# A causal mask of exponents made by GpSimd's selection of zero, with other constants and a later load in the order of work

**Profiler page.** One profiled execution on the slowest core, in us unless ns is written; L12 is line 12 of the kernel. 1 busy time (PEld: TensorE's weight loads), 2 busy tenths in 40 slices (PEclk: granted clock), 3 DMA queues, 4 the chain that ended last, 5 costly groups with the idle time before them and its releaser, 6 DMA issues.

```text
span 1231.2 us, 29283 instructions
## 1 busy us (share of the span) xinstructions
PE 997.6 (81%) x10327; PEld 751.0 (61%) x10327; DVE 824.8 (67%) x3027; ACT 552.6 (45%) x1083; POOL 520.9 (42%) x527
## 2 busy tenths in 40 slices
PE   5658769966697979987867669997787598898998
PEld 4547657755465757765544447774554367676776
DVE  5586547765476848877878558657888766525574
ACT  2214333642354655554545424564544534464533
POOL 2546666760161441241464523535377320217440
PEclk9769888997888989997989879998987899998999
DMA  8647696678656397823613786796621787675774
GB/s 202 205 149 216 192 261 182 189 205 228 167 166 148 106 245 170 196 92 64 134 41 112 191 218 166 214 251 161 145 61 56 170 246 182 179 205 151 230 206 136
DMA packets 159157, 210.38 MB, mean 171 GB/s; under 512 B 22532, under 2 KB 120068, under 8 KB 157956
## 3 DMA queue, kind: packets, MB, share of 16 engines
q1 hardware_dynamic: 144164, 178.08, 55.2%
q0 software_dynamic: 14848, 30.44, 8.6%
HBM read 142.37 MB, written 72.35 MB: 174 GB/s over the span
## 4 chain that ended last, share of the span: by engine, by line
PE 36%; DMA 14%; SPq 14%; DVE 13%; issue 12%; POOL 6%; ACT 4%; ACTq 0%; POOLq 0%; DVEq 0%
PE tile_ps L1327 8%; PE tile_ps L1319 7%; DMA xs_sb<-xs 6%; PE o_ps L1421 5%; DMA ys<-y_sb 4%; POOL xs L808 4%; DVE mx_raw L1222 3%; PE score_ps L1381 3%; POOL yg L822 2%; PE score_ps L1327 2%; PE score_ps L1282 2%; SPq L754 2%; ACT hid L855 2%; PE score_ps L1406 2%; SPq L700 2%
## 5 line engine op out<-in xcount | busy, mean ns | idle before, releaser
L808 POOL DMA_INDIRECT xs<-xn_r,slots x232 | 228.4, 984 | 268.9 <-DVE slots L1076 204.9
L822 POOL DMA_INDIRECT yg<-ys,y_slots x232 | 224.2, 966 | 189.1 <-DVE y_slots L1138 69.3
L1222 DVE TENSOR_REDUCE mx_raw<-score_ps 128x6 f32<-128x768 f32 x256 | 244.1, 954 | 61.3 <-PE score_ps L1282 59.5
L864 ACT ACTIVATE prob<-score_ps 128x768 f32<-128x768 f32 x256 | 207.6, 811 | 151.4 <-PE score_ps L1282 146.7
L855 ACT ACTIVATE hid<-tile_ps,wt 128x256 f32<-128x256 f32 x340 | 142.7, 471 | 211.8 <-PE tile_ps L1319 209.5
L1327 PE MATMUL tile_ps<-wt,hid 128*128 128x128 f32 x1360 | 198.4, 292 | 12.4 <-ACT hid L855 10.4
L1327 PEld LDWEIGHTS tile_ps<-wt,hid 128*128 128x128 f32 x1360 | 174.4, 200 | 31.7 <-ACT hid L855 23.3
L1319 PE MATMUL tile_ps<-xf,wt 128*128 128x256 f32 x584 | 163.5, 406 | 1.2 <-ACT xf L845 1.1
L1148 DVE TENSOR_TENSOR y_sb<-tile_ps,wt 128x256 f32<-128x256 f32 x170 | 71.8, 422 | 121.9 <-PE tile_ps L1327 102.2
L1381 PE MATMUL score_ps<-k_st,q_st 52*128 52x128 bf16 (+1 forms) x1024 | 91.6, 260 | 32.1 <-DVE mx_raw L1222 21.4
L1302 PE MATMUL tile_ps<-id_f,xs_sb 128*128 128x128 f32 x292 | 62.2, 304 | 68.2 <-DMA xs_sb<-xs 46.0
(11 more groups left out here) (144 smaller groups left out, 1501.0 us busy)
## 6 DMA issues: line engine op xcount, KB each, us to landing
wt<-wall_dram SPq DMA_DIRECT2D x206, 321.0 KB
xs_sb<-xs SPq DMA_DIRECT2D x158, 128.0 KB
ys<-y_sb SPq DMA_DIRECT2D x158, 128.0 KB
q_st<-zq SPq DMA_DIRECT2D x32, 384.0 KB
k_st<-zk SPq DMA_DIRECT2D x32, 384.0 KB
xs<-zeros_dram SPq DMA_DIRECT2D x54, 128.0 KB, 2.6
zq<-q_part SPq DMA_DIRECT2D x16, 384.0 KB
zk<-k_part SPq DMA_DIRECT2D x16, 384.0 KB
```

The costliest lines, as they stand in the source:

```text
L808: nc.gpsimd.indirect_dma_start(out=xs[g], out_offset=bass.IndirectOffsetOnAxis(ap=slots[:, n % R_BUFS, a * TT + tt:a * TT + tt + 1], axis= ...
L822: nc.gpsimd.indirect_dma_start(out=yg[:, n % 2, a, tt, :], out_offset=None, in_=ys[g], in_offset=bass.IndirectOffsetOnAxis(ap=y_slots[:, n ...
L864: nc.scalar.activation(prob[:, h:h + 2, b, :, :].rearrange("p h s n -> p h (s n)"), score_ps[:, 2:4, 0:3 * P], ACT.Exp).then_inc(exp_done, 1)
L1222: nc.vector.tensor_reduce(out=mx_raw[:, b, pair, :, :], in_=score_ps[:, 0:2, 0:3 * P].rearrange("p a (s n) -> p a s n", n=P), op=ALU.max, ...
```

**Starting point.**

| what | before |
|---|---|
| time, median of 3 runs | 1233.86 us (1231.26 to 1237.69) |
| the profiled execution's own time, and its span | 1232.97 us, 1231.2 us |
| busy: PE, PEld, DVE, ACT, POOL | 81%, 61%, 67%, 45%, 42% of the span |
| mean granted TensorE clock | 0.902 |
| chain that ended last, by engine | PE 36%, DMA 14%, SPq 14%, DVE 13%, issue 12%, POOL 6%, ACT 4% |
| mask matmuls of the exponents (L1282, `fexp_sb`) | 1024, 73.6 us in all |
| exponents (L864) | 256, 207.6 us in all |

**Task.**

```python
scores = jnp.einsum('bhid,bhjd->bhij', Q, K) / jnp.sqrt(jnp.float32(hd))
t = jnp.arange(T)
delta = t[:, None] - t[None, :]
causal_mask = delta < 0
decay = jnp.where(causal_mask, 0.0, -delta.astype(jnp.float32) ** ALPHA)
scores = jnp.where(causal_mask, -jnp.inf, scores) + decay
attn = jax.nn.softmax(scores, axis=-1)
out = jnp.einsum('bhij,bhjd->bhid', attn, V)
...
x = x + 0.5 * _L0_ffn_ref(_layernorm(x, axis=-1), ...)
x = x + _L0_attn_ref(_layernorm(x, axis=-1), ...)
x = x + 0.5 * _L0_ffn_ref(_layernorm(x, axis=-1), ...)
```

**Modification.** The masks of the exponents are no longer added by matmuls. Behind each beat of exponents a new step, `cut`, on GpSimd selects zero for the entries above the diagonal in the two 128x128 diagonal blocks of each of the two heads, and the product with V waits for `cut` and no longer for the exponents. The constant `fine_exp` and its load go. In the schedule most of TensorE's durations are smaller, the engines are free from other times than 0, the due times are other ones, the clearing of the idle rows of `xs` (`load_idle`) has a place of its own in the order and no longer stands ahead of it, and the loads of x from chunk 8 on and of the constant rows are put behind scatters of the first wave in the order.

```diff
-    "transpose_x": (("pe", 0.75), ("act", 0.65)), "split_x": (("dve", 1.15),),
+    "transpose_x": (("pe", 0.7), ("act", 0.65)), "split_x": (("dve", 1.15),),
...
-    "post_max": (("sp", 3.3), ("dma", 2.2)), "score_exp": (("pe", 0.62), ("act", 0.82)), "pv": (("pe", 1.55),),
+    "post_max": (("sp", 3.3), ("dma", 2.2)), "score_exp": (("pe", 0.32), ("act", 0.82)), "pv": (("pe", 1.44),),
+    "cut": (("pool", 0.9),), "take_pv": (("act", 0.6),), "normalise": (("pe", 0.6), ("dve", 0.55)), "transpose_o": (("pe", 0.6), ("act", 0.65)),
...
-DUE = {"prepare": 22.9, "route_1": 124.5, "next_1": 0.0, "route_2": 0.9, "tiles_1": 42.1, "tiles_2": 43.9, "gather_1": 0.0, "gather_2": 108.0, "maxima": 53.1}
-REACH, SLACK = 0.25, 0.05
+DUE = {"prepare": 78.9, "route_1": 202.6, "next_1": 5.8, "route_2": 0.0, "tiles_1": 16.7, "tiles_2": 20.8, "gather_1": 53.4, "gather_2": 203.9, "maxima": 33.4}
+REACH, SLACK = 0.25, 0.02
...
-    ended, free = {}, {e: 0.0 for e in ("pe", "dve", "act", "pool", "sp")}
+    ended, free = {}, {"pe": 9.6, "dve": 5.0, "act": 5.0, "pool": 4.0, "sp": 7.5}
...
+        if kind == "load_x" and s[1] >= 8:
+            need.append((("scatter", 1, 2, TT - 1), "pool"))
+        elif kind == "load_rows":
+            need.append((("scatter", 1, 1, TT - 1), "pool"))
...
+        elif kind == "cut":
+            c, u = s[1:]
+            need.append((("score_exp", c, u), "act"))
+            need.append((("cut", c, u - 1), "pool") if u else (("cut", c - 1, BEATS - 1), "pool") if c else None)
...
-            for g in range(NG):
-                sp.dma_start(xs[g][E * STRIDE[g]:ROWS[g], :], zeros[:, :]).then_inc(idle_cleared, 16)
...
+                if s[0] == "load_idle":
+                    for g in range(NG):
+                        sp.dma_start(xs[g][E * STRIDE[g]:ROWS[g], :], zeros[:, :]).then_inc(idle_cleared, 16)
...
+                if s[0] == "cut":
+                    c, u = s[1:]
+                    first, b = 2 * (u // 2) % 8, u % 2
+                    pool.wait_ge(exp_done, BEATS * c + u + 1)
+                    for h in (first, first + 1):
+                        diagonal = prob[:, h, b, 0:3:2, :]
+                        last = nc.gpsimd.affine_select(diagonal, diagonal, [[0, 2], [1, P]], ALU.is_ge, 0.0, base=0,
+                                                       channel_multiplier=-1)
+                    last.then_inc(cut, 1)
...
-                            mm(score_ps[:, 2 + a, cols], k[rows, pair, j0:j0 + P], q[rows, pair, j0:(b + 1) * T],
-                               start=j == 0, stop=False)
-                    for a in range(2):
-                        last = hide(score_ps[:, 2 + a, 0:3 * P], a, fexp_sb)
+                            last = mm(score_ps[:, 2 + a, cols], k[rows, pair, j0:j0 + P],
+                                      q[rows, pair, j0:(b + 1) * T], start=j == 0, stop=j == 1)
                     last.then_inc(exp_filled, 1)
...
-                    pe.wait_ge(exp_done, BEATS * c + 4 * g + 4)
+                    pe.wait_ge(cut, BEATS * c + 4 * g + 4)
```

More of the change, by code:

```diff
@@ L64 @@
 PARTS = {
-    "load_x": (("sp", 0.6), ("dma", 5.0)), "load_rest": (("sp", 1.8), ("dma", 4.0)), "load_rows": (("sp", 2.4), ("dma", 7.0)),
+    "load_idle": (("sp", 3.8), ("dma", 4.0)), "load_x": (("sp", 0.6), ("dma", 5.0)), "load_rest": (("sp", 1.8), ("dma", 4.0)), "load_rows": (("sp", 2.4), ("dma", 7.0)),
     "ln_stats": (("dve", 2.0),), "ln_rstd": (("pool", 1.05),), "ln_apply": (("dve", 1.4),), "seed": (("pool", 1.3),),
-    "transpose_x": (("pe", 0.75), ("act", 0.65)), "split_x": (("dve", 1.15),),
@@ L68 @@
-    "route": (("pe", 1.0), ("dve", 0.2)), "gate": (("dve", 2.5), ("act", 0.25)), "gate_end": (("dve", 0.8),),
-    "prefix": (("pe", 0.4), ("dve", 1.2)), "scatter": (("pool", 2.55), ("dma", 2.2)),
+    "transpose_x": (("pe", 0.7), ("act", 0.65)), "split_x": (("dve", 1.15),),
+    "route": (("pe", 0.93), ("dve", 0.2)), "gate": (("dve", 2.5), ("act", 0.25)), "gate_end": (("dve", 0.8),),
+    "prefix": (("pe", 0.37), ("dve", 1.2)), "scatter": (("pool", 2.55), ("dma", 2.2)),
     "table": (("dve", 2.6),), "tails": (("sp", 6.5), ("dma", 2.8)),
-    "tile_load": (("sp", 1.3), ("dma", 3.0)), "tile_x": (("pe", 0.45), ("act", 0.4)),
@@ L72 @@
-    "tile_up": (("pe", 1.0), ("act", 0.95)), "tile_down": (("pe", 1.05), ("dve", 0.45)), "tile_store": (("sp", 0.55), ("dma", 2.2)),
+    "tile_load": (("sp", 1.3), ("dma", 3.0)), "tile_x": (("pe", 0.42), ("act", 0.4)),
+    "tile_up": (("pe", 0.93), ("act", 0.95)), "tile_down": (("pe", 0.98), ("dve", 0.45)), "tile_store": (("sp", 0.55), ("dma", 2.2)),
     "find": (("dve", 0.85),), "gather": (("pool", 2.55), ("dma", 2.2)), "combine": (("dve", 2.8),), "store": (("sp", 0.6),),
-    "project_q": (("pe", 1.25), ("act", 0.6), ("dve", 0.7)), "split_q": (("act", 0.55), ("dve", 0.72)),
@@ L75 @@
-    "project_k": (("pe", 1.25), ("act", 0.6), ("dve", 0.7)), "split_k": (("act", 0.55), ("dve", 0.72)),
-    "project_v": (("pe", 1.0), ("dve", 1.15)), "bounce_out": (("sp", 3.6), ("dma", 5.0)), "bounce_in": (("sp", 2.2), ("dma", 10.0)),
-    "score_max": (("pe", 0.62), ("dve", 0.96)), "split_max": (("dve", 1.4),), "send_max": (("pe", 0.4), ("act", 0.55)),
-    "post_max": (("sp", 3.3), ("dma", 2.2)), "score_exp": (("pe", 0.62), ("act", 0.82)), "pv": (("pe", 1.55),),
-    "take_pv": (("act", 0.6),), "normalise": (("pe", 0.65), ("dve", 0.55)), "transpose_o": (("pe", 0.65), ("act", 0.65)),
@@ L80 @@
-    "project_o": (("pe", 1.0), ("dve", 0.7)),
+    "project_q": (("pe", 1.16), ("act", 0.6), ("dve", 0.7)), "split_q": (("act", 0.55), ("dve", 0.72)),
+    "project_k": (("pe", 1.16), ("act", 0.6), ("dve", 0.7)), "split_k": (("act", 0.55), ("dve", 0.72)),
+    "project_v": (("pe", 0.93), ("dve", 1.15)), "bounce_out": (("sp", 3.6), ("dma", 5.0)), "bounce_in": (("sp", 2.2), ("dma", 10.0)),
+    "score_max": (("pe", 0.58), ("dve", 0.96)), "split_max": (("dve", 1.4),), "send_max": (("pe", 0.37), ("act", 0.55)),
@@ L81 @@
+    "post_max": (("sp", 3.3), ("dma", 2.2)), "score_exp": (("pe", 0.32), ("act", 0.82)), "pv": (("pe", 1.44),),
+    "cut": (("pool", 0.9),), "take_pv": (("act", 0.6),), "normalise": (("pe", 0.6), ("dve", 0.55)), "transpose_o": (("pe", 0.6), ("act", 0.65)),
+    "project_o": (("pe", 0.93), ("dve", 0.7)),
 }
@@ L94, in turn_of @@
         return 16.0 * s[1] - 160.0
-    if kind in ("load_rest", "load_rows"):
+    if kind in ("load_rest", "load_rows", "load_idle"):
         return -80.0
@@ L116, in turn_of @@
         return 16 * c - DUE["maxima"] + 8 * s[2]
-    if kind == "score_exp":
+    if kind in ("score_exp", "cut"):
         return 16 * c + s[2]
@@ L128, in chains @@
     rows = [[(k, 1, c, n) for k in ("ln_stats", "ln_rstd")] for c, n in STATS_1]
-    rows += [[("load_x", c) for c in range(4, NC)], [("load_rest", i) for i in range(4)], [("load_rows", i) for i in range(3)]]
+    rows += [[("load_idle",)], [("load_x", c) for c in range(4, NC)], [("load_rest", i) for i in range(4)], [("load_rows", i) for i in range(3)]]
     for w in (1, 2):
@@ L154, in chains @@
         rows.append([("score_exp", c, u) for u in range(BEATS)])
+        rows.append([("cut", c, u) for u in range(BEATS)])
         rows.append([(k, c, g) for g in range(4) for k in ("pv", "take_pv")])
@@ L178, in after @@
         kind, need = s[0], []
-        if kind == "ln_stats":
+        if kind == "load_x" and s[1] >= 8:
+            need.append((("scatter", 1, 2, TT - 1), "pool"))
+        elif kind == "load_rows":
+            need.append((("scatter", 1, 1, TT - 1), "pool"))
+        elif kind == "ln_stats":
             w, c = s[1:3]
@@ L249, in after @@
             elif t == 0:
-                need.append((("tails", g), "dma"))
+                need += [(("tails", g), "dma"), (("load_idle",), "dma")]
             if g not in DENSE:
@@ L353, in after @@
             c, g = s[1:]
-            need += [(("score_exp", c, 4 * g + 3), "act"), (("project_v", c), "dve")]
+            need += [(("cut", c, 4 * g + 3), "pool"), (("project_v", c), "dve")]
             need.append((("take_pv", c, g - 1), "act") if g else (("take_pv", c - 1, 3), "act") if c else None)
+        elif kind == "cut":
+            c, u = s[1:]
+            need.append((("score_exp", c, u), "act"))
+            need.append((("cut", c, u - 1), "pool") if u else (("cut", c - 1, BEATS - 1), "pool") if c else None)
         elif kind == "take_pv":
@@ L472, in macaron_kernel @@
 def macaron_kernel(nc, x, wq, bq, wk, bk, wv, bv, wo, bo, wr, br, wall,
-                   ident, ident_b, half_id, fine_max, fine_exp, before, ones, qrows, krows, enum, base, fulls, upto, turn, zeros,
+                   ident, ident_b, half_id, fine_max, before, ones, qrows, krows, enum, base, fulls, upto, turn, zeros,
                    zq, zk, xs, ys, out):
@@ L503, in macaron_kernel @@
         fmax_sb = sb("fmax_sb", [P, 2, 64], BF16)
-        fexp_sb = sb("fexp_sb", [P, 2, 64], BF16)
         before_sb = sb("before_sb", [P, P], BF16)
@@ L651, in macaron_kernel @@
```

(6 more changed lines are left out.)

**After the run.** Faster: a run takes 2.8% less time than it did.

The changed kernel takes 1201.46 us as the median of 3 runs (1192.04 to 1203.92), where the kernel before took 1233.86 us. The ratio is 0.9715, with a 95% interval from 0.9647 to 0.9783: 2.9% faster. Its profiled execution took 1192.04 us over a span of 1190.3 us.

A forecast was written before the change was run, and what follows sets the result against it. The prediction took TensorE as nearest to a limit, busy 489 of 600 us, with VectorE 46 us behind. From 1233.9 it took 24 for masks and 2 for loads, added 2 for waiting V products: 1210 us, range 1185 to 1248.

The forecast's parts named there:

- The mask matmuls keep TensorE for 0.21 us in each of 256 beats: TensorE, attention beside expert tiles: dropping four mask matmuls per exponent beat frees at most 54 us, of which 24 us count.
- the other half of the 54 us: TensorE's freed time not counted as gain: it already waits about a fifth of that stage, and VectorE is 46 us behind.
- The selections take 0.9 us a beat: GpSimd, two selections per beat, 230 us in all: with 263 and 71 us, 564 of 600 us, so it just fits.
- 2 us for products with V that wait: Charge because selections share GpSimd's queue with gathers and scatters of 0.97 us, and probabilities have room for two groups only.
- The later due times of the gathers ease it: GpSimd's queue: later due times of the second wave's gathers ease the tight fit of the selections; no size given.
- the way to a slower kernel that the forecast named: Selections take 1.3 us a beat, GpSimd needs 667 us of 600, kernel ends near 1275 us; slower by over 0.5%: 0.21.
- The loads put later are worth 2 us: SyncE's queue early on: loads put later free it, worth perhaps 2 us.

**Why the time came out near the forecast, and why its reasons did not hold.**

The forecast was 1210 us in a range of 1185 to 1248, and 1201.46 us were measured. The direction and the size were right, and the mechanism was wrong: the forecast put the gain on the mask, and the moved mask costs time. The main cause of the measured gain is the new order of work. With the old matmul masks and only the order, the constants and the loads changed, the kernel took 1177.0 us where the kernel before took 1230.3 us, a ratio of 0.9555 (0.9486 to 0.9624). The whole change has 0.9715 (0.9647 to 0.9783). Moving the mask to GpSimd therefore loses 24 us of it again by the medians (1201.5 - 1177.0) and 20 us by the ratios, whose intervals don't touch. That the sum came out near is luck: the order's gain of 53 us, for which it had no term, less the 20 to 24 us that the moved mask costs, leaves about 30 us, and the forecast gave 24 us to the mask.

- **The mask matmuls keep TensorE for 0.21 us in each of 256 beats, 54 us, and 24 of them come back in the time.** This step failed. The matmuls did go, and in a beat the score matmuls are followed by the next work after 0.22 us instead of 0.38. But with no mask at all in the new order the kernel took 1171.2 us, 6 us less than with the matmul masks, and the intervals of the two ratios overlap. In the profiled executions TensorE's busy time is 971.0 us in the one and 986.3 us in the other: 15 us less, though the mask matmuls' durations add up to 74.5 us, since those durations overlap with others and the other matmuls took 16 us longer in sum (the granted clock was 0.907 in the mean, and 0.918 with the mask). The forecast let the other half of the 54 us end in waits; TensorE's idle time is 187 us without the mask and 189 us with it, so what was lacking was not lost in waits: the busy time itself fell by far less than 256 times a distance between starts.
- **The selections take 0.9 us a beat, 230 us in all, and just fit into GpSimd's time; 2 us for products with V that wait.** The price was right (0.83 us, 198 us in all). The count of GpSimd's room was not: it put all 256 beats into the 600 us between 400 and 1000, though the products with V run from 224 to 1151 us in the kernel before. In these 600 us 362 of the 512 selections ran, with 141 us, and GpSimd was busy 363 us in all. The cost was not right either: against no mask the selections cost 22 us by the ratios and 30 us by the medians. Four things in the traces with and without selections answer to that. TensorE waits 13.1 us for selections ahead of its products with V. It needs 988.0 us instead of 971.0 for the same 9303 matmuls, at a granted clock of 0.894 instead of 0.907. GpSimd has 17% of the chain that ended last instead of 8%, and waits 171 us in front of selections for exponents. And VectorE needs 863.0 us where it needs 823.8 without selections, 39 us more for the same 3027 instructions; 15 of them are in the weighted sums of gathered rows, of which some stand still while GpSimd works through a run of selections, and the rest is spread over operations with under 3 us each. The forecast had the selections as a load on GpSimd's queue alone. How the cost divides between these four, and why the clock was lower, was not tried.
- **The later due times of the gathers ease it.** Apart from the loads, the order of work came up in this half sentence only, with no term in the sum, and it was the place where the result was decided. With the mask moved in the old order, without time kept for selections, the kernel took 1352.8 us, 10% more than before: the selections stand in GpSimd's queue ahead of scatters and gathers and wait there for exponents, 306 us in all, and TensorE waits 100 us for them. So the way to a slower kernel that the forecast named, GpSimd's queue, is real, though not by the price of a selection. A spare share of GpSimd's time does not avoid it; how much of the 10% comes from the places of the selections and how much from the old constants was not tried.
- **The loads put later are worth 2 us.** Not settled. With the loads at their old places in the changed kernel two comparable executions took 1198.7 and 1209.7 us, and the changed kernel took 1192.0 to 1203.9 us. TensorE's wait for the weights of the first tiles grew from 8.2 to 18.2 us.

What in the order brings the 53 us is known only in part. The nine new due times alone made the kernel before 1.9% slower (1253.4 us, where it took 1226.6 us beside it), and the new durations, start times and loads with the old due times made it 1.8% slower (1251.0 us). They help only together. Each half by itself lengthens some of TensorE's waits: with the due times alone those for rows of tiles, for banks and for normalised rows are 91.7 us where they were 85.6, and with all but the due times they are 57.2 us, but those for maxima and exponents are 84.1 us where they were 40.9. With both halves the first are 48.1 us and the second 45.5. The products with V then run over 852 us instead of 927, and TensorE's idle time falls from 234 us to 189 us and its busy time from 998 to 986 us. Which constant needs which due time was not tried.

The Trainium skill, "SBUF — State Buffer", section "SBUF: two separate sides", says that VectorE and GpSimd share a pair of ports under an exclusive lock, which a VectorE operation with two inputs in SBUF also needs against a GpSimd operation that reads SBUF, and that the loser is held for the whole instruction. The trace shows the hold and not its cause, and agrees in kind: the operation that suffers most reads two tiles in SBUF, and its total grew from 66.1 to 81.0 us. With all of the new order but the due times, and no selections, one of these sums took 1.375 us beside a single addition of GpSimd of 1.313 us, as one instruction's hold would have it. The changed kernel differs in extent: there the hold lasted through a gapless run of instructions (4.965 us beside an addition of 1.25 us and ten selections of about 0.37 us each), not through one.

**What to carry to other kernels.**

When one change carries both a new mechanism and a re-tuned order, forecast them as two terms, and test each with the other held: here the mechanism cost 20 to 24 us and the order brought 53, and the forecast gave the sum of the two to the mechanism. Take the removal of short matmuls at the difference in busy time, not at the sum of their durations or at a distance between starts: here these were 15, 74 and 54 us, and the kernel with no mask took 6 us less. Before handing work to a half idle GpSimd, look at what VectorE reads from SBUF meanwhile and at what stands behind in GpSimd's queue, and keep a place in GpSimd's order for each piece.

**What the runs showed of the hardware.**

A VectorE instruction with two inputs in SBUF can stand still for most of a run of GpSimd instructions without gaps: a sum of 128x128 elements that takes 347 ns in the median, and 385 ns at most in the kernel without a mask, took up to 4965 ns beside an addition and ten selections, and up to 4146 ns in the kernel with selections and the loads at their old places. An addition alone holds it too: without selections one sum took 1375 ns beside an addition of 1313 ns, in the kernel with all of the new order but the due times. In one order of work TensorE's mean granted clock was 0.913 to 0.922 with mask matmuls, 0.893 to 0.907 with no mask and 0.885 to 0.894 with selections on GpSimd; the cause was not tried. Selections over 128x256 elements of 4 bytes took 417 ns in the mean and follow each other every 0.37 us (ten in 3.67 us).
